# Palette attention with the heads stationary on column tiles, and six stages' weights loaded in the layer norm before each

**Trace summary.** One profiled execution on the slowest core, in us unless ns is written; L12 is line 12 of the kernel. 1 busy time (PEld: TensorE's weight loads), 2 busy tenths in 40 slices (PEclk: granted clock), 3 DMA queues, 4 the chain that ended last, 5 costly groups with the idle time before them and its releaser, 6 DMA issues. The chain is left out here.

```text
span 8287.2 us, 207529 instructions
## 1 busy us (share of the span) xinstructions
PE 6253.3 (75%) x89706; PEld 4424.9 (53%) x89706; DVE 4767.9 (58%) x10339; ACT 2844.1 (34%) x5043; POOL 82.7 (1%) x162
## 2 busy tenths in 40 slices
PE   4977777775688865056677588888888888888788
PEld 3346655664588854044223255555555555555566
DVE  4863232316978852721887666665666666666543
ACT  2432322320000012011664244444444444444444
POOL 0000000000000000000000000000000000000000
PEclk9997555555889975566778799998999999999999
DMA  1221111111110000100000000000000000000000
GB/s 30 94 79 33 48 33 38 42 26 63 41 38 18 17 7 19 43 4 0 2 1 5 8 2 2 2 2 2 2 2 2 2 2 2 2 2 2 2 9 8
DMA packets 136057, 152.63 MB, mean 18 GB/s; under 512 B 30902, under 2 KB 116079, under 8 KB 135023
## 3 DMA queue, kind: packets, MB, share of 16 engines
q1 hardware_dynamic: 133791, 137.45, 6.0%
q10 hardware_dynamic: 1359, 1.95, 0.1%
HBM read 77.06 MB, written 62.50 MB: 17 GB/s over the span
## 5 line engine op out<-in xcount | busy, mean ns | idle before, releaser
L2694 PE MATMUL ps<-pal_onehot,pal_gram 128*92 128x465 f32 (+1 forms) x1536 | 756.1, 574 | 101.2 <-DVE pal_onehot L3076 101.1
L2844 ACT ACTIVATE pal_rext<-ps 92x465 f32<-92x465 f32 (+1 forms) x768 | 425.2, 554 | 694.5 <-PE ps L2694 694.5
L3076 DVE TENSOR_SCALAR pal_onehot<-ps,pal_key_sb 92x465 f32<-92x465 f32 (+1 forms) x768 | 519.7, 690 | 224.5 <-PE ps L2686 224.5
L2714 PE MATMUL ps<-pal_rel,pal_w_sb 128*128 128x450 f32 (+1 forms) x768 | 459.4, 684 | 127.3 <-DVE pal_rel L3024 127.3
L2704 PEld LDWEIGHTS ps<-pal_onehot,pal_rext 128*51 128x51 f32 x15872 | 450.1, 139 | 165.5 <-ACT pal_rext L2844 81.9
L2704 PE MATMUL ps<-pal_onehot,pal_rext 128*51 128x45 f32 x15872 | 491.5, 229 | 54.8 <-ACT pal_rext L2844 37.4
L2719 PEld LDWEIGHTS ps<-pal_heads,pal_act 128*120 128x120 f32 x2944 | 392.7, 199 | 136.4 <-issue 128.7
L2854 ACT ACTIVATE pal_act<-ps,pal_b1s 128x450 f32<-128x450 f32 (+1 forms) x384 | 249.3, 649 | 568.5 <-PE ps L2714 568.0
L836 DVE TENSOR_TENSOR fs_share<-ps,fs_mask 128x384 f32<-128x384 f32 x64 | 30.1, 534 | 706.3 <-PE ps L625 706.3
L1048 PE MATMUL ps<-fr_terms,ident 123*123 123x192 f32 x2304 | 433.6, 352 | 0.0
L1052 PE MATMUL ps<-fr_terms,ident 123*123 123x192 f32 (+1 forms) x1560 | 330.0, 371 | 129.5 <-DVE fr_terms L1168 129.2
(11 more groups left out here) (490 smaller groups left out, 12294.2 us busy)
## 6 DMA issues: line engine op xcount, KB each, us to landing
fw_fields<-fw_made SPq DMA_DIRECT2D x64, 460.0 KB
fs_xq<-fw_fields SPq DMA_DIRECT2D x32, 368.0 KB, 5.2
fr_z<-fw_z SPq DMA_DIRECT2D x32, 184.5 KB
fr_state<-fw_r SPq DMA_DIRECT2D x16, 369.0 KB
fs_xr<-fw_fields SPq DMA_DIRECT2D x32, 184.0 KB, 5.1
fs_xv<-fw_fields SPq DMA_DIRECT2D x32, 184.0 KB, 3.6
fs_xw<-fw_fields SPq DMA_DIRECT2D x32, 184.0 KB, 3.0
fw_r<-fs_r SPq DMA_DIRECT2D x64, 92.0 KB, 2.7
```

Source lines behind the costliest of these rows:

```text
L2694: nc.tensor.matmul(ps[0:T, GATHER_AT[j % 2]:GATHER_AT[j % 2] + (u1 - u0) * KM], gram[:, :], onehot[:, h, u0 * KM:u1 * KM], start=True, sto ...
L2714: nc.tensor.matmul(ps[:, HIDDEN_AT[s % 2]:HIDDEN_AT[s % 2] + wide], w1[:, :], rel[:, s % 2, 0:wide], start=True, stop=True).then_inc(hidde ...
L2844: nc.scalar.activation(rext[0:T, h, u0:u1, 0:KM], ps[0:T, GATHER_AT[j % 2]:GATHER_AT[j % 2] + (u1 - u0) * KM].rearrange("t (s k) -> t s k" ...
L3076: nc.vector.tensor_scalar(onehot[0:T, h, u0 * KM:u1 * KM], ps[0:T, SPREAD_AT[j % 2]:SPREAD_AT[j % 2] + (u1 - u0) * KM], key[:, 0:1], None, ...
```

**Timings so far.**

- median of three runs: 8289.59 us
- profiled execution: 8290.06 us, span 8287.2 us
- mean granted clock of TensorE: 0.816
- TensorE busy: 6253.3 us (75%)
- TensorE weight loads: 4424.9 us (53%)
- VectorE busy: 4767.9 us (58%)
- ScalarE busy: 2844.1 us (34%)
- head products (L2719): 2944 records, 370.3 us busy, 251 ns each
- crossing products (L2773) in one batch element: 92 records, 2.81 us
- wait before the first product of palette attention (L2642): 41.7 us

**Computes.**

```python
h = h + _L0_ffn_ref(_layernorm(h), ...)      # mod: depth_ffn
h = h + _L1_attn_ref(_layernorm(h), ...)     # win: not touched
h = h + _L1_ffn_ref(_layernorm(h), ...)      # top1: top1_experts
h = h + _L2_attn_ref(_layernorm(h), ...)     # pair: pair_attention
h = h + _L2_ffn_ref(_layernorm(h), ...)      # gate: gated_ffn
h = h + _L3_attn_ref(_layernorm(h), ...)     # pal: palette_attention
h = h + _L3_ffn_ref(_layernorm(h), ...)      # moe: top2_experts

def _L3_attn_ref(x, ...):                    # 4 branches, the 15 best keys of each query
    ...
    rel = jnp.concatenate([G, feat_a[..., None], delta[..., None]], -1)
    h = _mlp(rel, W1, b1, W2, b2)            # 17 -> 64 -> 64
    z = jnp.tanh(h @ Wc + bc)                # two coordinates of each key
    mix = jnp.where(keep, (h @ Wm + bm)[..., 0], -jnp.inf)
    w = jnp.nan_to_num(jax.nn.softmax(mix, axis=-1), nan=0.0)
    samples = _grid_sample_border(palette, z)
    V = jnp.sum(samples * w[..., None], axis=3)
    y = jnp.einsum('brtd,rdm->brtm', V, Wo).mean(axis=1)
    return y
```

**Change tried.** Six stages get their weight tiles from an object `Early`, which lives in a scope around the layer norm and the stage; its loads are issued by SyncE in the layer norm's block. In palette attention the heads become the stationary side, padded to 32 columns, three versions of them for three column ranges; the activations are the moving side, up to 240 columns at a time, on four column tiles. Twelve products follow after the last `hidden`: nine can run when the fifth part's activation is done, the last three, all on the fourth column tile, wait for the sixth. ScalarE copies the result to SBUF, TensorE turns it back in two transposes between the crossing products and the sums, and ScalarE takes the coordinates and the mixing weight from there, behind the copies of the shares.

```diff
+class Early:
+    def __init__(self, nc, ctx, tag, c, tiles):
+        self.ready = ctx.enter_context(nc.semaphore(f"{tag}_weights"))
+        ctx.callback(ctx.clear)
+        self.tiles, self.sources = [], []
+        for name, shape, source in tiles:
+            self.tiles.append(ctx.enter_context(nc.sbuf_tensor(f"{tag}_{name}_sb", shape, F32)))
+            self.sources.append(c[source] if isinstance(source, str) else source)
+        self.loaded = 16 * len(self.tiles)
+    def load(self, sp):
+        for to, source in zip(self.tiles, self.sources):
+            sp.dma_start(to[:, :], source).then_inc(self.ready, 16)
...
-def layer_norm(nc, m, src, dst, tag, gain=None, shift=None):
+def layer_norm(nc, m, src, dst, tag, gain=None, shift=None, early=None):
...
+            if early is not None:
+                early.load(sp)
...
-def palette_attention(nc, m, c):
+def palette_attention(nc, m, c, early):
...
-        heads = tile("heads", [128, 6])
+        heads = tile("heads", [128, PAIRS, 32])
+        raw = tile("raw", [128, 2 * CH])
...
-        @block.sync
-        def _(sp):
-            for to, name in loads:
-                sp.dma_start(to[:, :], c[name]).then_inc(weights, 16)
...
-            def place(n, s):
-                pe.wait_ge(act_ready, n * NSUP + s + 1)
-                for k in chunks(s):
-                    ins = nc.tensor.matmul(ps[0:CH, PLACE_AT + 6 * k:PLACE_AT + 6 * k + 6], hid[:, k * CH:(k + 1) * CH], heads[:, :], start=True, stop=True)
-                if s == NSUP - 1:
-                    ins.then_inc(placed, 1)
+            def place(n):
+                ready = FIRST[NSUP - 1] * RN // (2 * CH)
+                early = [(c, k) for k in range(PAIRS) for c in range(4) if c * PAIRS + PAIRS <= ready]
+                late = [(c, k) for k in range(PAIRS) for c in range(4) if c * PAIRS + PAIRS > ready]
+                pe.wait_ge(act_ready, (n + 1) * NSUP - 1)
+                for c, k in early + late:
+                    if (c, k) == late[0]:
+                        pe.wait_ge(act_ready, (n + 1) * NSUP)
+                    at_ = (c * PAIRS + k) * 2 * CH
+                    wide = min(2 * CH, NCH * CH - at_)
+                    ins = nc.tensor.matmul(ps[c * TILE:(c + 1) * TILE, HEADS_AT:HEADS_AT + wide], heads[:, k, :], hid[:, at_:at_ + wide], start=(k == 0), stop=(k == PAIRS - 1))
+                ins.then_inc(placed, 1)
+            def turn_placed(n):
+                pe.wait_ge(place_copied, n + 1)
+                pe.sem_inc(pe_gap, 1)
+                for k in range(2):
+                    to = ps[0:CH, PLACE_AT:PLACE_AT + 256].rearrange("p (c x r) -> p x c r", c=4, r=4)[:, :, :, 2 * k:2 * k + 2]
+                    ins = nc.tensor.transpose(to, raw[:, k * CH:(k + 1) * CH], m.ident[:, :])
+                ins.then_inc(place_turned, 1)
...
-                    if s >= 1:
-                        place(n, s - 1)
                     if not last and s in FRONT:
                         FRONT[s](n + 1)
-                place(n, NSUP - 1)
+                place(n)
...
                 relations(n, first, last)
                 if not first:
-                    sample(n - 1, 1 - p)
+                    cross(n - 1, 1 - p)
+                turn_placed(n)
+                if not first:
+                    sums(n - 1)
                 turn_mix(n)
...
+            def copy_placed(n):
+                act.wait_ge(placed, n + 1)
+                nc.scalar.activation(raw[:, :], ps[:, HEADS_AT:HEADS_AT + 2 * CH], ACT.Copy).then_inc(place_copied, 1)
...
                 activations(n, p, first, last)
+                copy_placed(n)
+                if not first:
+                    copy_shares(n - 1)
                 positions(n)
                 if not first:
-                    sample(n - 1)
+                    values(n - 1)
...
-        layer_norm(nc, m, h[:, :], xn[:, 0:F], "pal_ln")
-        palette_attention(nc, m, c)
+        with Layer(nc) as first:
+            early = Early(nc, first, "pal", c, [("w", [D, (BR + 1) * D], "pal_w"),
...
+                                            ("wo", [2 * D, 2 * D], "pal_wo")])
+            layer_norm(nc, m, h[:, :], xn[:, 0:F], "pal_ln", early=early)
+            palette_attention(nc, m, c, early)
...
```

More of the change, by code:

```diff
@@ L1244, with depth_ffn @@
 KEPT = max(1, T // 2) - 1
-def depth_ffn(nc, m, c):
+def depth_ffn(nc, m, c, early):
+    w1, b1, w2, b2, wr, br = early.tiles
+    weights = early.ready
     with Layer(nc) as ctx:
[L1250 to L1255, removed]
         y = ctx.enter_context(nc.sbuf_tensor("mod_y", [T, F], F32))
@@ L1298, in _ @@
             dve.sem_inc(y_read, 2)
-            dve.wait_ge(weights, 96)
+            dve.wait_ge(weights, early.loaded)
             y3 = y[:, :].rearrange("p (b d) -> p b d", d=D)
@@ L1335, in _ @@
             nc.tensor.transpose(ps[0:T, 3584:3584 + B], keptT[:, :], m.ident[0:B, 0:B]).then_inc(kept_turned, 1)
-            pe.wait_ge(weights, 96)
+            pe.wait_ge(weights, early.loaded)
             pe.wait_ge(t.ones_set, 2)
@@ L1360, in _ @@
             act.sem_inc(act_ready, 1)
-            act.wait_ge(weights, 96)
+            act.wait_ge(weights, early.loaded)
             act.wait_ge(kept_turned, 1)
@@ L1624, with top1_experts @@
 FAR = 1.0e30
-def top1_experts(nc, m, c):
+def top1_experts(nc, m, c, early):
     CH = E1 * H1 // 128
+    wr, w1, w2, b2, spread, count = early.tiles
+    weights = early.ready
     with Layer(nc) as ctx:
[L1635 to L1640, removed]
         logits = ctx.enter_context(nc.sbuf_tensor("top1_logits", [T, G, E1], F32))
@@ L1662, in top1_experts @@
         ps = m.ps
-        @block.sync
-        def _(sp):
-            for to, name in ((wr, "top1_wr"), (w1, "top1_w1"), (w2, "top1_w2"), (b2, "top1_b2"), (spread, "top1_spread")):
-                sp.dma_start(to[:, :], c[name]).then_inc(weights, 16)
-            sp.dma_start(count[:, :], c["count"][:, 0:E1].broadcast_to([T, E1])).then_inc(weights, 16)
         @block.gpsimd
@@ L1764, with pair_attention @@
 KC = T // 4
-def pair_attention(nc, m, c):
+def pair_attention(nc, m, c, early):
     NP = B // 2
@@ L1775, in pair_attention @@
     PIECE = KK * T
+    w, mlp, b = early.tiles
+    weights = early.ready
     with Layer(nc) as ctx:
-        w = ctx.enter_context(nc.sbuf_tensor("pair_w_sb", [128, 3 * D], F32))
-        mlp = ctx.enter_context(nc.sbuf_tensor("pair_mlp_sb", [128, NJ * 32], F32))
-        b = ctx.enter_context(nc.sbuf_tensor("pair_b_sb", [T, 1], F32))
         xT = ctx.enter_context(nc.sbuf_tensor("pair_xT", [128, 2, T], F32))
@@ L1887, in weigh @@
                 ins.then_inc(out_ready, 1)
-            pe.wait_ge(weights, 48)
+            pe.wait_ge(weights, early.loaded)
             turn_x(0)
@@ L2020, in add_out @@
                 nc.vector.tensor_tensor(group, ps[0:T, O_BANK:O_BANK + 2 * D].rearrange("p (s g d) -> p s g d", s=2, g=NGRP), group, ALU.add).then_inc(added, 1)
-            dve.wait_ge(weights, 48)
+            dve.wait_ge(weights, early.loaded)
             for r in range(NP):
@@ L2043, with gated_ffn @@
 E2 = 8
-def gated_ffn(nc, m, c):
+def gated_ffn(nc, m, c, early):
+    w1, b1, wg, bg, wd, bd, count = early.tiles
+    weights = early.ready
     with Layer(nc) as ctx:
[L2049 to L2055, removed]
         xT = ctx.enter_context(nc.sbuf_tensor("gate_xT", [ROWS_PE, 2, GT], F32))
@@ L2091, in gated_ffn @@
         X_BANK, C_AT, H_BANK, R_BANK, B_AT, Y_BANK = 0, 384, 512, 1536, 1536 + 256, 2048
[L2093 to L2098, removed]
         @block.gpsimd
@@ L2154, in bias @@
                 nc.tensor.matmul(ps[0:T, B_AT:B_AT + G * D], chosenT[:, :], bd[:, :], start=True, stop=True).then_inc(bias_ready, 1)
-            pe.wait_ge(weights, 112)
+            pe.wait_ge(weights, early.loaded)
             pe.wait_ge(cleared, 2)
@@ L2199, in copy_chosen @@
                 nc.scalar.activation(chosenT[0:G * E2, :], ps[0:G * E2, C_AT:C_AT + T], ACT.Copy).then_inc(chosenT_ready, 1)
-            act.wait_ge(weights, 112)
+            act.wait_ge(weights, early.loaded)
             act.wait_ge(cleared, 2)
@@ L2244, in take @@
                 step(nc.vector.tensor_reduce(y[:, q * D:(q + 1) * D], prod[:, q % 2, :].rearrange("t (e d) -> t d e", d=D), X, ALU.add))
-            dve.wait_ge(weights, 112)
+            dve.wait_ge(weights, early.loaded)
             for n in range(NG):
@@ L2255, in _, with top2_experts @@
             dve.wait_ge(bias_read, NG)
-def top2_experts(nc, m, c):
+def top2_experts(nc, m, c, early):
+    wg, w1, b1, w2, b2, count = early.tiles
+    weights = early.ready
     with Layer(nc) as ctx:
[L2261 to L2266, removed]
         xT = ctx.enter_context(nc.sbuf_tensor("moe_xT", [ROWS_PE, 2, GT], F32))
@@ L2302, in top2_experts @@
         X_BANK, S_AT, R_BANK, B_AT, H_BANK, Y_BANK = 0, 384, 512, 512 + 256, 1024, 3072
[L2304 to L2308, removed]
         @block.gpsimd
@@ L2518 @@
 NBATCH = NQ // BATCH
+PAIRS = -(-NCH // 8)
```

(110 more changed lines are left out.)

62 lines of the change are left out of this document (11 added, 51 removed).

**Forecast.** TensorE was taken to set the pace in the palette body, though not everywhere. Gains of 35 us at six stage starts and 102 us in the body (1.6 us times 64) gave 8153 us, range 8085 to 8225 us.

**After the run.** Change in run time: -2.6%.

The changed kernel takes 8080.29 us, the median of three runs (8072.16 to 8081.05). The ratio to the kernel before is 0.974, with a 95% interval of 0.9698 to 0.9782.

What follows compares the result with a forecast made beforehand.

Steps and rivals of the forecast that it cites:

- Loads under the layer norms: Starts of six stages: weight loads run under the layer norm, palette attention's 12.5 us nearly all goes; 35 us for all six.
- First eight head products hidden in a wait: Palette body: the first eight stand before the 1.54 us wait for VectorE; removing them only lengthens that wait.
- Next 16 and six head records: Palette body: the next 16 go, 1.9 us, counted as 1.7 us before rotated tokens are needed; the next six give 0.7 us.
- Tail 0.6 us longer: Palette body's end: 16 records, 1.89 us, become nine early products, 1.4 us, and three late, 1.1 us: 0.6 us more.
- net of 1.6 us a pass: Palette body: net gain about 1.7 us a batch element, of which 1.6 us is kept, times 64: 102 us.
- The clock as the way to slower: Palette body: longer wait keeps TensorE at 1.2 GHz, losing about 7 us a batch element, near 8600 us; slower: chance 0.04.

**Why the prediction was right in its direction and too small.**

The change made the kernel 209 us faster, 8289.59 to 8080.29 us; 137 us were forecast, with a lower bound of 8085 us. The step that failed is the clock: it stood in the prediction only as a way to lose time, and the time that the old head products lost by it was put at nothing.

**Main cause.** The old head products of palette attention cost more through TensorE's clock than through their own time. A pass is the loop's work for one batch element. Between 64 batch elements lie 63 passes, which shrank by 168 us; compared at the full clock alone they shrank by 0.81 us each (46.25 to 45.44 us), 51 us, and the other 117 us were spent over a full-clock pass. This shows in two ways. The usual (median) pass fell from 47.77 to 45.99 us, 112 us in all; the forecast had 102 us. And the passes that are longer than the usual one, 73 us over it in all before, are 17 us over it after: 56 us that the forecast had at nothing, and most of the 72 us by which the gain went past it. Those long passes come with the old head products, whose form is 120 activation columns stationary and six columns moving: while they stand in the loop, TensorE's clock stays at 1.2 GHz for stretches of up to 30.7 us, five of them of 23.9 us, and a pass takes 57 us and more; with the heads stationary and up to 240 columns moving no stretch is over 6.8 us. The test: fifteen products of the old form a pass, put back into the changed kernel as extra work, made it 8251.28 us, some 170 us more, with eleven stretches of 17.1 us at 1.2 GHz. Eight products a pass with 240 columns moving, at the same places and of about the same time on TensorE, made it only 8129.08 us, with no stretch over 10.2 us.

**Loads under the layer norms: right.** Forecast 35 us for the starts of the six stages whose weights are now loaded in the layer norm ahead; between fixed points of the two traces they shrank by 35.5 us, palette attention by 11.7 us and each of the others by 3.1 to 7.3 us. (The row for top1 holds the window stage too.) With these loads alone the kernel took 8249.9 us against 8300.19 us, 24 to 61 us less, which agrees.

**First eight head products hidden in a wait: right.** The first eight records in the loop stand before a wait for VectorE, and the forecast gave nothing for them. The wait grew from 1.54 to 2.48 us, and nothing was won there.

**Next 16 and six head records, 1.7 and 0.7 us: the first right, the second too large.** The forecast let TensorE gain until it needs the tokens that VectorE scales to unit length. Between the two usual passes read, TensorE's transposes of these tokens began 1.68 us earlier after the pass's first relation (15.68 us before, 14.00 us after), and the last `hidden` (the product with the first weights) 1.92 us earlier: so 1.68 us, and some 0.25 us for the six records. But the 1.68 us are mostly the clock's, as both passes had it down for 3.4 us just there. In full-clock passes the same point came at 14.24 and 14.00 us, a gain of 0.24 us. With the products gone, TensorE reaches the tokens early and waits 1.24 us for them at the full clock; a short fall of the clock is taken out of that wait, where before it lengthened the pass by 1.5 us. The forecast came out here because it was read from a usual pass, with its clock down; it did not say that the clock was what it counted.

**Tail 0.6 us longer: wrong.** Behind the last part, the last 16 records of the old form became twelve products, nine early and three late. The nine early products took 1.2 us until the crossing products began, near the 1.4 us forecast. The three late ones, all on the fourth column tile, I counted as 1.1 us in a row; in fact the crossing products on the other column tiles start meanwhile. Between the two passes read, the last `hidden` came 1.92 us earlier and the sums 2.04 us earlier, so the tail lost nothing. With one more wait, which holds the crossing products back until all head products are done, a full-clock pass is 0.44 us longer, and the kernel took 8096.24 us. The six records' 0.45 us too much and the tail's 0.7 us too little partly cancel, so that the net of 1.6 us a pass lies near the 1.78 us of the median pass partly by luck. The Trainium skill, TensorEngine Tiling (Array Packing), section When to Use Tiling, names a swap of the stationary and the streaming operand with column tiling for a small moving dimension, four column tiles where that is 32. The trace agrees in kind: 46 records, 5.4 us at 1.89 us for 16 of them, became 24 of 2.00 us when nothing overlaps them.

**The clock as the way to slower: the step that failed, with the wrong sign.** I had feared that the longer wait for VectorE would keep the clock down for the 7.7 us behind it, and put no gain on the clock. The clock does fall there (in the usual pass read, the relations behind the wait took 1.54 us instead of 1.15 us), but for 3.4 us, as in the usual pass before. What changed is that the long stretches are gone: 387 us at 1.2 GHz in the 63 passes before, 285 us after, and the longest stretch 30.7 and 6.8 us. I treated the clock as a risk of the new form; it was a cost of the old one. The Trainium skill, TensorE: Matmul & The Clock Gate, section What's actually happening, says that the measured clock has two levels only, half and full. The traces agree: the granted clock in them is 0.50 or 1.00 at any time (0.50 for the 23.9 us in the pass of 57.08 us), the crossing products take 2.81 us at one and 5.33 us at the other, and a pass's mean of 0.79 is a mixture.

What stays open: how much of the 56 us falls to chance from one execution to the next (the old body had 8 passes at a mean clock of 0.85 or less in one trace and 11 in another, and a trace shows one execution), and which feature of the small products holds the clock down, their six moving columns or their many weight loads (30 records a pass against 16 of the wide ones).

**What to carry to other kernels.**

Read a loop over many of its passes, with the granted clock beside each, before its records are summed: the passes at the full clock show what the work costs, and the others what a fall of the clock adds to it, which is less where a wait behind it can take it up (0.55 us here, against 1.5 us). Products with few moving columns can cost more than their busy time shows; where the small operand can be the stationary one, swap them, and price the swap also by the passes at a low clock that it may end. And when the last products of a group sit on one column tile, look at what follows on the others before counting them as a row of their own.

**What the runs showed that was not expected.**

- In a row of 46 small products without a gap TensorE's clock fell inside the row: 7.01 us instead of 5.4 us (46 records at 0.118 us), and 5.33 us instead of 2.81 us for the crossing products behind it. All of them put at the end of a pass made the kernel 8576.36 us, 326 us more than where they had stood between the parts (both with the early loads).
- Extra work made the clock better: with eight wide products added to each pass, 33 of 63 passes were at the full clock, against 7 without them, and the pass at full clock grew by 1.02 us while the kernel grew by 49 us, less than 63 * 1.02 = 64 us.
- Products on one column tile and those of a later instruction on the others run at the same time: the crossing products began at 5922.52 us, and head products still started at 5922.71 us and later.
